# Edge sums of a graph layer: two nodes in one VectorE operation, the second sum got as a difference

## The edit

Every tile is now treated alike. VectorE takes nodes 0 to 5 two at a time: three operations of 256 columns into `prod`, each with the sum of both nodes, which goes into the second node's place in `agg`. Nodes 6 and 7 stay single. ScalarE sums the first node of each pair from `prod`, at the end of a graph it copies these sums into `agg`, and GpSimd then subtracts them from the sums of both in one operation per graph (`rest`), which stands behind the fifth pair of the next graph and, for the last graph, at the end. The node products of PE and their relus stand a little later in the next graph.

```diff
-WIDE = (((0, 2, 1), (4, 14, 2)),) + (((0, 6, 2), (8, 14, 2)),) * 7
+PAIRED = 3
+POOL_REST = 4
-PE_NODE = (4, 9, 13)
-ACT_BIAS, ACT_PREP, ACT_NODE, ACT_ROOT = (0, 6), (1, 6), (2, 4), 6
+PE_NODE = (6, 10, 13)
+ACT_BIAS, ACT_PREP, ACT_NODE, ACT_ROOT = (0, 6), (1, 6), (3, 5), 6
...
+        def paired(n):
+
+            return n % 2 == 0 and n // 2 < PAIRED
+
+        def firsts(a):
+
+            return a.rearrange("p (t q two) -> p t q two", q=TJ // 2, two=2)[:, :, 0:PAIRED, 0]
+
+        def seconds(a):
+            return a.rearrange("p (t q two) -> p t q two", q=TJ // 2, two=2)[:, :, 0:PAIRED, 1]
...
         @block.gpsimd
         def _(pool):
+            def rest(b):
+                pool.wait_ge(first_saved_of, b + 1)
+                nc.gpsimd.tensor_tensor(seconds(agg[:, b, :]), seconds(agg[:, b, :]), firsts(agg[:, b, :]),
+                                        ALU.subtract).then_inc(rest_set, 1)
...
+                if b and p == POOL_REST:
+                    rest(b - 1)
...
+            rest(B - 1)
...
-            def sum_wide(tile):
+            def sum_firsts(tile):
                 b, t = divmod(tile, TILES)
-                act.wait_ge(z_free, freed(tile, 1))
-                for n in range(TJ):
-                    p = prod[:, (wides(tile) - 1) % P_RING, n, :]
-                    to = wide_sums[:, b % 2, t * TJ + n:t * TJ + n + 1]
+                for n in range(0, 2 * PAIRED, 2):
+                    if n % HALF == 0:
+                        act.wait_ge(z_free, freed(tile, n // HALF))
+                    p = prod[:, tile % P_RING, n, :]
+                    to = first_sums[:, b % 2, t * TJ + n:t * TJ + n + 1]
                     ins = nc.scalar.activation(p, p, ACT.Copy, accum_out=to)
-                ins.then_inc(wide_summed, 1)
+                ins.then_inc(first_summed, 1)
...
+            def save_firsts(b):
+                act.wait_ge(first_summed, TILES * (b + 1))
+                nc.scalar.activation(firsts(agg[:, b, :]), firsts(first_sums[:, b % 2, :]), ACT.Copy
+                                     ).then_inc(first_saved_of, 1)
...
-            def narrow_half(tile, half):
+            def edges(tile, half):
                 b, t = divmod(tile, TILES)
+                dve.wait_ge(z_ready, 2 * tile + half + 1)
+                if half == 0 and tile >= P_RING:
+                    dve.wait_ge(first_summed, tile - P_RING + 1)
                 for n in range(half * HALF, (half + 1) * HALF):
...
+                    if n % 2 and paired(n - 1):
+                        continue
+                    last = n + paired(n)
+                    e = z_of(tile)[:, n:last + 1, :]
...
                     ins = nc.vector.scalar_tensor_tensor(
-                        out=e, in0=e, scalar=neg_b_e2[:], in1=adj_of(tile)[:, n, :], op0=ALU.max,
-                        op1=ALU.mult, accum_out=agg[:, b, j:j + 1])
+                        out=prod[:, tile % P_RING, n:last + 1, :] if paired(n) else e, in0=e, scalar=neg_b_e2[:],
+                        in1=adj_of(tile)[:, n:last + 1, :], op0=ALU.max, op1=ALU.mult,
+                        accum_out=agg[:, b, t * TJ + last:t * TJ + last + 1])
                 ins.then_inc(z_free, 1)
...
-                    pe.wait_ge(wide_saved, GROUPS[g][-1] + 1)
+                    pe.wait_ge(rest_set, GROUPS[g][-1] + 1)
```

More of the change, by code:

```diff
@@ L102, in build_gnn @@
         first_ps = act_bank[:, 0:2 * N]
-        wide_sums = act_bank[:, 2 * N:4 * N].rearrange("p (s n) -> p s n", s=2)
+        first_sums = act_bank[:, 2 * N:4 * N].rearrange("p (s n) -> p s n", s=2)
         node_bank = ps("node_bank", [H, BANK])
@@ L129, in build_gnn @@
         z_free = sem("z_free")
-        wide_summed = sem("wide_summed")
-        wide_saved = sem("wide_saved")
+        first_summed = sem("first_summed")
+        first_saved_of = sem("first_saved_of")
+        rest_set = sem("rest_set")
         eye_added = sem("eye_added")
@@ L179, in std2 @@
             return node_bank[:, 2 * N + 2 * F:2 * N + 2 * F + 2]
-        def wides(tile):
-            return sum(wide(n) for n in range(tile + 1))
         def freed(tile, half):
-            before = sum(1 if wide(n) else 2 for n in range(tile))
-            return before + (1 if wide(tile) else half + 1)
+            return 2 * tile + half + 1
         def v_of(b):
@@ L290, in relu_y @@
                 nc.scalar.activation(slot, slot, ACT.Relu).then_inc(y_ready, 1)
-            def sum_wide(tile):
+            def sum_firsts(tile):
                 b, t = divmod(tile, TILES)
-                act.wait_ge(z_free, freed(tile, 1))
-                for n in range(TJ):
-                    p = prod[:, (wides(tile) - 1) % P_RING, n, :]
-                    to = wide_sums[:, b % 2, t * TJ + n:t * TJ + n + 1]
-                    ins = nc.scalar.activation(p, p, ACT.Copy, accum_out=to)
-                ins.then_inc(wide_summed, 1)
[L301 to L305, removed]
+                for n in range(0, 2 * PAIRED, 2):
[3 more added lines that the diff above has]
+                    to = first_sums[:, b % 2, t * TJ + n:t * TJ + n + 1]
+                    ins = nc.scalar.activation(p, p, ACT.Copy, accum_out=to)
+                ins.then_inc(first_summed, 1)
[3 more added lines that the diff above has]
+                                     ).then_inc(first_saved_of, 1)
             def spread_bias():
@@ L357, in _ @@
                     if b and p == 0:
-                        save_wide(b - 1)
+                        save_firsts(b - 1)
                     if b in ends and p in ACT_NODE:
@@ L371, in _ @@
                     for tile in (2 * pair, 2 * pair + 1):
-                        if wide(tile):
-                            sum_wide(tile)
-            save_wide(B - 1)
+                        sum_firsts(tile)
+            save_firsts(B - 1)
             node_relu(LAST, 0)
@@ L405, in adj_of @@
                 return adj_wide[:, tile // CHUNK % A_RING, tile % CHUNK]
-            def narrow_half(tile, half):
+            def edges(tile, half):
                 b, t = divmod(tile, TILES)
+                dve.wait_ge(z_ready, 2 * tile + half + 1)
+                if half == 0 and tile >= P_RING:
+                    dve.wait_ge(first_summed, tile - P_RING + 1)
                 for n in range(half * HALF, (half + 1) * HALF):
-                    if n % HALF == 0:
-                        dve.wait_ge(z_ready, 2 * tile + half + 1)
                     if tile == ALL - 1 and n == TJ - LATE:
                         dve.wait_ge(z_ready, 2 * ALL + 1)
-                    j = t * TJ + n
-                    e = z_of(tile)[:, n, :] if n < TJ - LATE or tile < ALL - 1 else z_of(ALL)[:, n - TJ + LATE, :]
+                    if n % 2 and paired(n - 1):
+                        continue
+                    last = n + paired(n)
+                    e = z_of(tile)[:, n:last + 1, :]
+                    if tile == ALL - 1 and n >= TJ - LATE:
+                        e = z_of(ALL)[:, n - TJ + LATE:last + 1 - TJ + LATE, :]
                     ins = nc.vector.scalar_tensor_tensor(
-                        out=e, in0=e, scalar=neg_b_e2[:], in1=adj_of(tile)[:, n, :], op0=ALU.max,
-                        op1=ALU.mult, accum_out=agg[:, b, j:j + 1])
+                        out=prod[:, tile % P_RING, n:last + 1, :] if paired(n) else e, in0=e, scalar=neg_b_e2[:],
+                        in1=adj_of(tile)[:, n:last + 1, :], op0=ALU.max, op1=ALU.mult,
+                        accum_out=agg[:, b, t * TJ + last:t * TJ + last + 1])
                 ins.then_inc(z_free, 1)
[L421 to L427, removed]
             def norm(g, step):
@@ L461, in _ @@
                     for half in range(2):
[L462 to L465, removed]
+                        edges(tile, half)
                         for step, at in enumerate(DVE_NORM):
@@ L539, in node_product @@
                             out_x_product(g, k, b)
-                        pe.wait_ge(wide_saved, B)
+                        pe.wait_ge(first_saved_of, B)
                     nc.tensor.matmul(node_ps(g)[:, 0:cols], b_rows[:], flat(adj_nat[:, first:first + size]), start=True,
```

## The computation

```python
node2edge = relu(concat(x[i], x[j]) @ W_e1 + b_e1)   # for every edge (j, i), 128 wide
edge2edge = relu(node2edge @ W_e2 + b_e2)
out = einsum('bij,bijh->bjh', adj, edge2edge)        # weighted sum over i, for every node j
out = relu(out @ W_n1 + b_n1)
out = relu(out @ W_n2 + b_n2)
out = concat(x, out) @ W_out + b_out
result = layernorm(x + out)
```

## Where the time went without the edit

| | before |
|---|---|
| time, median of 3 runs | 258.0 us (257.42 to 258.58) |
| time of the profiled execution | 257.16 us |
| its span, slowest core | 255.4 us (252.6 to 255.4) |
| PE busy | 243.4 us, 95% |
| VectorE (DVE) busy | 240.6 us, 94% |
| ScalarE (ACT) busy | 232.2 us, 91% |
| GpSimd (POOL) busy | 222.3 us, 87% |
| DMA, mean | 269 GB/s |
| edge operations of VectorE | 632 of one node, 49 of a whole tile |
| sums of ScalarE | 392 |

### Profiler output for the unedited kernel

One profiled execution on the slowest core, in us unless ns is written; L12 is line 12 of the kernel. 1 busy time (PEld: TensorE's weight loads), 2 busy tenths in 40 slices (PEclk: granted clock), 3 DMA queues, 4 the chain that ended last, 5 costly groups with the idle time before them and its releaser, 6 DMA issues.

```text
span 255.4 us, 3824 instructions; the slowest of 8 cores (252.6 to 255.4 us)
## 1 busy us (share of the span) xinstructions
PE 243.4 (95%) x601; PEld 109.3 (43%) x601; DVE 240.6 (94%) x1367; ACT 232.2 (91%) x917; POOL 222.3 (87%) x67
## 2 busy tenths in 40 slices
PE   5999999999999999999999999999999999999943
PEld 2444533444435454343435454443434445444421
DVE  3997969998999999999999999999999999999992
ACT  5899999999999999898989999898989999899922
POOL 2999999999999999999998999999998999991000
PEclk9999999999999999999999999999999999999985
DMA  4999999999999999999999999999999999940000
GB/s 121 318 314 271 322 283 308 290 304 314 307 314 313 307 308 311 325 320 328 300 308 316 323 291 320 278 308 305 309 307 305 275 311 349 330 139 7 3 0 10
DMA packets 11587, 68.78 MB, mean 269 GB/s; under 512 B 2279, under 2 KB 2665, under 8 KB 3882
## 3 DMA queue, kind: packets, MB, share of 16 engines
q1 hardware_dynamic: 11562, 68.53, 87.4%
HBM read 68.26 MB, written 0.26 MB: 268 GB/s over the span
## 4 chain that ended last, share of the span: by engine, by line
PE 57%; DVE 25%; DMA 14%; SPq 2%; issue 1%; ACT 1%
PE z_ps L514 53%; DVE z_ps L416 18%; DMA adj_wide<-adj_t 13%; DVE prod L425 5%; SPq L234 1%; DMA first_pack<-pack 1%; PE node_bank L489 1%; DVE y_out L453 1%; PE node_bank L545 1%; PE node_bank L541 1%; PE node_bank L549 1%; DVE std L442 0%; PE act_bank L549 0%; PE act_bank L545 0%; PE act_bank L477 0%
## 5 line engine op out<-in xcount | busy, mean ns | idle before, releaser
L514 PE MATMUL z_ps<-y_ring,edge_sb 128*128 128x512 f32 x510 | 229.2, 601 | 2.4 <-ACT y_ring L272 1.3
L259 POOL TENSOR_TENSOR y_ring<-vu 128x2048 f32<-128x2048 f32 x56 | 200.4, 3607 | 3.7 <-PE z_ps L514 2.8
L416 DVE SCALAR_TENSOR_TENSOR z_ps<-z_ps,neg_b_e,adj_wide 128x128 f32<-128x128 f32 x632 | 175.9, 354 | 2.3 <-DMA adj_wide<-adj_t 2.2
L514 PEld LDWEIGHTS z_ps<-y_ring,edge_sb 128*128 128x128 f32 x510 | 94.4, 191 | 125.4 <-issue 80.0
L290 ACT ACTIVATE y_ring<-y_ring 128x2048 f32<-128x2048 f32 x62 | 122.2, 2034 | 0.7 <-POOL y_ring L259 0.7
L298 ACT ACTIVATE prod<-prod 128x128 f32<-128x128 f32 x392 | 106.7, 392 | 9.9 <-DVE prod L425 9.8
L416 DVE DVE_READ_ACCUMULATOR z_ps<-z_ps,neg_b_e,adj_wide 128x1 f32 x632 | 89.5, 142 | 0.0
L298 ACT ACTIVATION_READ_ACCUMULATOR prod<-prod 128x1 f32 x392 | 88.0, 254 | 0.0
L425 DVE SCALAR_TENSOR_TENSOR prod<-z_ps,neg_b_e,adj_wide 128x1024 f32<-128x1024 f32 x49 | 62.7, 1280 | 2.9 <-DMA adj_wide<-adj_t 2.4
L259 POOL TENSOR_TENSOR y_ring<-first_vu 128x2048 f32<-128x2048 f32 x6 | 21.4, 3608 | 4.3 <-ACT first_vu L345 4.3
L389 DVE TENSOR_SCALAR y_ring<-act_bank,first_vu 128x128 f32<-128x128 f32 x16 | 4.2, 344 | 3.5 <-ACT first_vu L345 3.5
(11 more groups left out here) (62 smaller groups left out, 43.6 us busy)
## 6 DMA issues: line engine op xcount, KB each, us to landing
adj_wide<-adj_t SPq DMA_DIRECT2D x60, 1024.0 KB, 33.4
adj_wide<-adj_first SPq DMA_DIRECT2D x8, 512.0 KB, 10.9
adj_nat<-adj_n SPq DMA_DIRECT2D x1, 512.0 KB, 33.9
x_sb<-x_ones SPq DMA_DIRECT2D x1, 260.0 KB
out<-y_out SPq DMA_DIRECT2D x3, 64.0 KB, 31.7
node_sb<-node_pack SPq DMA_DIRECT2D x1, 161.0 KB, 23.0
first_pack<-pack SPq DMA_DIRECT2D x1, 97.5 KB
edge_sb<-edge_pack SPq DMA_DIRECT2D x1, 64.5 KB, 2.0
```

Of the source, the lines that this page charges most:

```text
L259: nc.gpsimd.tensor_tensor(y, each_v, each_u, ALU.add).then_inc(y_sum, 1)
L416: ins = nc.vector.scalar_tensor_tensor(out=e, in0=e, scalar=neg_b_e2[:], in1=adj_of(tile)[:, n, :], op0=ALU.max, op1=ALU.mult, accum_out=a ...
L514: nc.tensor.matmul(rows(z), w_e2, rows(y), start=True, stop=True).then_inc(z_ready, 1)
```

## Measured

Run time went down by 1.3%.

| | before | after |
|---|---|---|
| time, median of 4 runs each | 258.18 us (257.42 to 258.58) | 255.17 us (253.91 to 255.65) |
| ratio to before, 95% interval | | 0.987 (0.983 to 0.991) |
| profiled execution: its time, span of its slowest core | 257.16, 255.4 us | 255.24, 253.5 us |
| mean of the 8 cores' spans | 253.7 us | 250.9 us |
| last edge operation starts, mean of the cores | 246.7 us | 242.2 us |

A forecast was written before the change was run, and what follows sets the result against it. It took PE, VectorE, ScalarE and GpSimd as nearly full, with VectorE ending last: -5.5 us of its work, +1 us idle on early transfers, +1.3 us at the end, sum -3.2 us; predicted 255.0 us, range 251.8 to 259.5.

The forecast's parts named there:

- VectorE's work: Edge operations on VectorE: 1.75 us a tile, 225 us for 128 tiles instead of 230, taking 5.5 us from the engine ending last.
- The pace of 3.67 us for a pair of tiles: Steady pace in the middle of the run, from VectorE's first edge operation near 13 us to its last ending at 248.5.
- Early wait for transfers: The early stretch waits on adjacency transfers, so about 1 us of VectorE's gain is idle there.
- Longer end: After VectorE's last operation, one sum, one save and GpSimd's difference come before the first node product: about 1.3 us with waits.
- ScalarE just as full, but harmless: ScalarE makes 384 sums instead of 392, 2 us less; 3.5 us for a pair of tiles, more evenly spread but just as full.
- The feared loss of 0.1 us a pair of tiles: Strongest slower case: ScalarE's waits make relu late, PE and VectorE wait, end near 260.5 us; slower overall given 0.20.
- GpSimd, forecast to end near 230 us as before: GpSimd keeps 62 sums, gains seven differences of 0.3 us, ends near 230 us; not the bound, its lead over VectorE shrinks.
- The 7 us reckoned from its last sum to the last edge operation: Chain from GpSimd's end near 230 us to the last edge operation: some 7 us, so GpSimd is not the bound.

## Afterwards

### Why the prediction was right, and where its terms were off

Forecast were 255.0 us (251.8 to 259.5) and faster by over 0.5%; measured 255.17 us, 1.2% faster. The main cause of the gain is VectorE's shorter edge work: pairs of nodes at 0.405 us instead of two nodes at 0.27 us each or whole tiles at 1.20 us make 225.4 us of it instead of 230.1. When 40 tiles got one pair of nodes less, which puts this work back and leaves all tiles nearly alike, the kernel took 258.7 us, 1.003 times the time before. PE shows it too: between 110 and 230 us it paused for 3.3 to 3.7 us on every core before, for 0.1 to 1.3 us after, and for 4.0 to 4.2 us with the work put back.

- **VectorE's work, forecast 5.5 us less.** Right in mechanism; the operations themselves give 4.7 us. The term does not quite follow from its own figures: 3 x 0.40 + 2 x 0.27 is 1.74 us a tile and not 1.75, 128 x 1.75 is 224 us and not 225, and 230 less 225 is 5 and not 5.5; measured are 1.761 us a tile. The pace of 3.67 us for a pair of tiles was worked out from a first edge operation near 13 us, which starts at 9.1 us in the trace; between 98 and 241 us the pace before is nevertheless 3.68 us. The stretch of edge operations without its waits for transfers shrank by 5.7 us: besides the 4.7 us, VectorE lost its waits for PE (0.9 us a core before, about nothing after).
- **Early wait for transfers, forecast 1 us of the gain lost.** Measured 1.4 us: the waits for adjacency rows grew from 1.6 to 3.0 us a core, in one execution each. That a faster VectorE waits more is shown for a large step, as with 18 us of its work left out the waits were 9.8 us a core. That the change itself made the 1.4 us is not: with VectorE's work put back the waits stayed at 3.0 us. Nor are they only early ones: on the slowest core 4.1 of 5.6 us lie between 50 and 110 us. With half of each adjacency transfer left out they fell to 0.7 us a core and the kernel took 252.0 us. The time is that of the slowest core, and that is one with many of these waits, 253.5 us against 249.0 for the best.
- **Longer end, forecast 1.3 us.** Measured 1.7 us. The last sum, the save and GpSimd's difference took 1.1 to 1.3 us, as forecast; the transfer of the output at the end took 0.6 us more, which was not forecast and whose cause is open. Both went when the last tile was taken one node at a time.
- **ScalarE just as full, but harmless.** Right: with two thirds of its sums left out the kernel took 0.986 times the time before instead of 0.987. The feared loss of 0.1 us a pair of tiles in its waits didn't come, though ScalarE is at 29.5 of 30 us in the middle of the run: PE had its input in time. From the tenth pair of tiles on, relu was done with a pair 1.2 to 2.0 us before PE began it (medians of the cores), against 1.7 to 1.9 us before the change; at its tightest, on four cores, it was 0.05 us.
- **GpSimd, forecast to end near 230 us as before.** Right on the slowest core (about 229.8), and its waits for a free slot went from 2.8 us to none; on this core 1.8 us of waits for ScalarE's saves came in their place. The 7 us reckoned from its last sum to the last edge operation are 12.3 us on a core with few waits for transfers, and 11.5 us with 18 us of VectorE's work left out: PE was not yet at that pair.
- **The step that was missing: the room under VectorE.** PE was named as full and not costed; GpSimd was said to be about 6 us from being the bound (230 + 7 against 243). PE is the next bound, and the change already reaches it: on the cores with few waits for transfers it starts an edge matmul record every 0.43 us and pauses for 0.1 us in 120, where it paused for 3.3 to 3.7 us before. With 18 us of VectorE's work left out, the kernel got only about 4 us faster, and 1.6 us on a core that never waited for transfers, none of it in the stretch where PE runs through. There PE came to the last pair of tiles 3.7 us after ScalarE was done with it, so neither GpSimd nor ScalarE held it up. The miss did no harm, since the 4.7 us just fitted in, but any larger saving on VectorE would have been forecast far too large.

Against the forecast, the work gave back 0.8 us less, transfers and the end took 0.4 us more each; the vanished waits for PE gave 0.9 us and the earlier start 0.3 us that weren't forecast. They nearly cancel, which is luck and not accuracy.

### What to carry to other kernels

Cost an engine's work by the distance from start to start, and the fixed part of an operation separately from its columns: the 0.14 us that merging two nodes saves here (2 x 0.273 - 0.405) are the fixed part of one operation. When several engines are nearly full, their busy time does not tell which one sets the pace: look for the one whose distance from start to start never rises above its smallest, and work out for each how early it could end by itself before believing a saving on one of them. And where the time is that of the slowest core, a faster engine shows its worth on the cores that don't wait for transfers, and only a part of it in the time.

### What the runs showed that was not expected

- The transfer of the output at the very end takes 2.4 to 2.7 us from the last write of `y_out` to the end of the span in the changed kernel, 1.9 us before, with 40 tiles of fewer pairs, and with the last tile single. The instructions behind the last node product are the same in all of them. What makes the 0.6 us was not found.
- Waits for adjacency differ much from core to core in one execution, 1.1 to 5.6 us, at the same 1 MB for each transfer. Halving the traffic drew the cores' spans from 249.0 to 253.5 us together to 248.7 to 249.9 us.
